# Moving VectorE's mask multiplications between other places of an attention half, with a second bank for the last mix and another order of weight loads

## The diff under test

Between the two tables of chunks, VectorE's gets two new places ahead of the keys of pairs 2 and 3 ("key2", "key3") and one ahead of the second query ("query1"); 11 chunks instead of 16 are masked before "rest", which takes the other 9. The last mix of the second half writes bank 0 instead of bank 1 and waits for the last query's bank instead of ScalarE's copy of the mix before it. The loads of the attention weights are issued in other places of the stream of chunks. After the second half, the two small copies `row_parts(1)` are written ahead of `choose(1)` instead of behind it.

```diff
-DVE_AHEAD = {"start": 1, "norm": 3, "clip0": 0, "scan0": 1, "clip1": 0, "scan1": 0, "first": 1, "pair0": 2,
-             "pair1": 1, "pair2": 3, "pair3": 4}
+DVE_AHEAD = {"start": 1, "norm": 3, "clip0": 0, "scan0": 1, "clip1": 0, "scan1": 0, "query1": 1, "first": 0,
+             "key2": 1, "pair0": 1, "key3": 2, "pair1": 0, "pair2": 2, "pair3": 0}
...
+        def mix_bank(i):
+
+            return bank[0 if i == 2 * HP - 1 else 1]
...
-                if n == NCH - 1:
+                if n == NCH:
                     sp.dma_start(wa_sb[:], w_a).then_inc(wa_in, 16)
+                if n == NCH + 2:
                     sp.dma_start(wqkv_sb[:, 2 * INNER:3 * INNER], w_qkv[:, 2 * INNER:3 * INNER]).then_inc(wv_in, 16)
-                if n == NCH:
+                if n == NCH + 1:
                     sp.dma_start(wqkv_sb[:, 0:2 * INNER], w_qkv[:, 0:2 * INNER]).then_inc(wqk_in, 16)
+                if n == NCH + 7:
                     sp.dma_start(wout_sb[:], w_out.rearrange("(c p) d -> p c d", p=P)).then_inc(wout_in, 16)
...
-                    nc.scalar.activation(aoT[:, hp, :], bank[1], ACT.Copy).then_inc(ao_done, 1)
+                    nc.scalar.activation(aoT[:, hp, :], mix_bank(i), ACT.Copy).then_inc(ao_done, 1)
...
                 scaled_query(0)
                 scaled_key(1)
+                after("query1")
                 scaled_query(1)
                 after("first")
...
                     mask_scores(hp)
                     if hp + 2 < HP:
+                        after(f"key{hp + 2}")
                         scaled_key(hp + 2)
                         scaled_query(hp + 2)
                     after(f"pair{hp}")
...
+            dve.wait_ge(scale2_done, 2)
+            row_parts(1)
             choose(1)
-            row_parts(1)
             probability(1)
...
+                    elif i == 2 * HP - 1:
+                        pe.wait_ge(q_done, i + 1)
                     else:
                         pe.wait_ge(ao_done, i)
                     pe.wait_ge(att_done, i + 1)
...
-                            mm = nc.tensor.matmul(bank[1][odd * DH:(odd + 1) * DH, t], vv_both[:, g, h * DH:(h + 1) * DH],
+                            mm = nc.tensor.matmul(mix_bank(i)[odd * DH:(odd + 1) * DH, t], vv_both[:, g, h * DH:(h + 1) * DH],
```

## What the kernel has to compute

```python
# 1. masked projection: x (64, 5000), weight (16, 5000, 128), mask (5000, 128)
h = einsum('bg,egp->bep', x, weight * mask) + bias            # (64, 16, 128)
# 2. attention over the 16 positions of each sample, 8 heads of 64, on layernorm(h), then RMS norm
q, k, v = split(x @ w_qkv + b_qkv);  a = sigmoid(x @ w_a + b_a)
a_cum = exp(cumsum(log(clip(a, 1e-10, 1)), axis=-2))
sim = (q * SCALE * a_cum) @ (k / max(a_cum, 1e-8)).T          # no softmax
h = h + (where(causal_mask, 0, sim) @ v) @ w_out + b_out
# 3. mixture of experts on layernorm(h): top-1 route, one FFN of 128-512-128 per token
h = h + prob_max * expert_ffn[argmax(softmax(xt @ Ws + bs))](xt)
```

## The kernel as it stood

| what | value |
|---|---|
| time, median of 3 runs | 227.76 us (227.4 to 227.95) |
| the profiled execution's own time | 229.26 us, span 227.2 us |
| TensorE busy, mean granted clock | 185.8 us (82% of the span), 0.977 |
| VectorE busy | 173.3 us (76%) |
| ScalarE busy | 61.2 us (27%) |
| chain that ended last, by engine | PE 43%, DVE 25%, DMA 16%, issue 6% |
| its largest line | VectorE's mask multiplication L689, 18% |
| DMA rate in the slice from 56.8 to 62.5 us | 418 GB/s |
| last matmul of the second half's sums ends | 137.97 us |

### Profiler output for the unedited kernel

One profiled execution on the slowest core, in us unless ns is written; L12 is line 12 of the kernel. 1 busy time (PEld: TensorE's weight loads), 2 busy tenths in 40 slices (PEclk: granted clock), 3 DMA queues, 4 the chain that ended last, 5 costly groups with the idle time before them and its releaser, 6 DMA issues.

```text
span 227.2 us, 3927 instructions
## 1 busy us (share of the span) xinstructions
PE 185.8 (82%) x1465; PEld 92.2 (41%) x1465; DVE 173.3 (76%) x281; ACT 61.2 (27%) x141; POOL 42.3 (19%) x69
## 2 busy tenths in 40 slices
PE   0079674679889999999989899999998696999980
PEld 0012111121212432345533136325787344999970
DVE  0447879999997999788999975697774774788730
ACT  1000000000001429721110002669521402766640
POOL 7970000000000110000000001010005250366651
PEclk9999799999999999999999999999999799999996
DMA  7899999999999999999989705960000012320000
GB/s 176 315 404 420 423 427 417 423 423 418 418 385 418 417 414 409 422 418 295 421 304 388 303 0 169 420 247 3 3 4 27 24 48 63 78 76 26 15 25 0
DMA packets 13006, 57.28 MB, mean 252 GB/s; under 512 B 2656, under 2 KB 5378, under 8 KB 7740
## 3 DMA queue, kind: packets, MB, share of 16 engines
q1 hardware_dynamic: 10964, 54.85, 61.6%
q0 software_dynamic: 1088, 2.12, 2.7%
q10 hardware_dynamic: 936, 0.08, 0.3%
HBM read 52.47 MB, written 5.02 MB: 253 GB/s over the span
## 4 chain that ended last, share of the span: by engine, by line
PE 43%; DVE 25%; DMA 16%; issue 6%; SPq 3%; ACT 2%; POOL 2%; DVEq 0%; POOLq 0%
DVE ring L689 18%; DMA ring<-in_w_main 9%; PE bank L1033 7%; PE bank L1277 6%; PE bank L1287 6%; DMA ring<-in_w_rest 5%; PE bank L1163 4%; PE bank L1084 3%; PE bank L1130 3%; PE bank L1170 2%; PE bank L1192 2%; PE bank L1210 2%; PE bank L1147 2%; PE bank L1140 2%; SPq L391 1%
## 5 line engine op out<-in xcount | busy, mean ns | idle before, releaser
L1033 PE MATMUL bank<-ring,xT 128*64 128x512 f32 (+1 forms) x320 | 82.4, 643 | 26.8 <-DVE ring L689 15.5
L689 DVE TENSOR_TENSOR ring<-ring,maskt 128x2048 f32<-128x2048 f32 (+1 forms) x39 | 85.3, 2230 | 9.7 <-DMA ring<-in_w_main 9.5
L1033 PEld LDWEIGHTS bank<-ring,xT 128*64 128x64 f32 (+1 forms) x320 | 21.3, 143 | 80.2 <-DVE ring L689 40.5
L560 ACT ACTIVATE hraw<-bank 128x512 f32<-128x512 f32 x2 | 1.2, 597 | 86.2 <-DVE stats L693 86.2
L516 POOL DMA_DIRECT2D h_rows<-hraw x4 | 2.4, 606 | 115.8 <-ACT hraw L560 115.8
L526 POOL DMA_INDIRECT out_tower<-kraw,ks x15 | 16.8, 1123 | 20.3 <-DVE kraw L1001 12.0
L652 ACT ACTIVATE cum<-bank,att 128x128 f32<-128x128 f32 x60 | 17.1, 368 | 8.4 <-PE bank L1277 8.3
L1277 PE MATMUL bank<-gl,att 128*128 128x128 f32 x120 | 16.2, 278 | 0.8 <-ACT gl L642 0.6
L1277 PEld LDWEIGHTS bank<-gl,att 128*128 128x128 f32 x120 | 14.6, 192 | 1.6 <-ACT gl L642 1.1
L509 POOL DMA_INDIRECT sorted_rows<-rows,slot_i x8 | 7.8, 970 | 28.9 <-DVE slot_i L775 27.1
L1041 PE MATMUL bank<-restart,ones_bf 128*128 128x512 bf16 x42 | 11.2, 417 | 0.0
(11 more groups left out here) (158 smaller groups left out, 220.7 us busy)
## 6 DMA issues: line engine op xcount, KB each, us to landing
ring<-in_w_main SPq DMA_DIRECT2D x38, 1024.0 KB, 13.0
sorted_rows<-zero_rows SPq DMA_DIRECT2D x4, 726.0 KB, 16.2
ring<-in_w1b SPq DMA_DIRECT2D x1, 2064.0 KB, 8.4
ring<-in_w SPq DMA_DIRECT2D x1, 2048.0 KB, 13.0
maskt<-in_m_main SPq DMA_DIRECT2D x3, 512.0 KB, 14.1
xT<-in_x_t SPq DMA_DIRECT2D x1, 1248.0 KB
ring<-in_w_main SPq DMA_DIRECT2D x2, 512.0 KB
ks<-sorted_rows SPq DMA_DIRECT2D x15, 66.0 KB, 1.8
```

The costliest lines, as they stand in the source:

```text
L689: nc.vector.tensor_tensor(v[:, r:r + step], v[:, r:r + step], m, ALU.mult).then_inc(masked, 1)
L1033: mm = nc.tensor.matmul(sums(half)[s * B:(s + 1) * B, :], xT[0:k, t, :], v[0:k, i, s * NU:(s + 1) * NU, :], start=(t == GT - 1), stop=(t = ...
```

## Forecast, written ahead of the run

VectorE's masking was taken as the limit in the first half's attention, so its idle time counted. Terms 3.1 + 0.7 + 0.1 + 0.2 = 4.1 us off 227.76 gave 223.7 us, range 222.4 to 225.6.

## Measured

The edit saved 1.7% of the run time.

| what | before | after |
|---|---|---|
| time, median of 4 runs each | 227.85 us (227.40 to 229.44) | 224.12 us (223.92 to 224.44) |
| ratio after / before, 95% interval | | 0.9829, 0.9804 to 0.9854 |
| span of the profiled execution | 227.2 us | 222.2 us |
| start of the first half's statistics | 71.58 us | 70.14 us |
| start of the second half's statistics | 138.08 us | 133.39 us |

A forecast was written before the change was run, and what follows sets the result against it.

The forecast's parts named there:

- VectorE, at 2.2 us a chunk against TensorE's 1.78, sets the pace there: First half's attention: VectorE masking second-half chunks is the limit, TensorE waits for masks, so VectorE's idle time counts.
- 3.1 us from chunks put into the three gaps: First half's attention: landed chunks fill VectorE's idle 1.35, 0.71 and 1.00 us; all 3.1 us reach the second half's sums.
- 0.7 us from loading the weights later: Second half's first chunk: gate and value weights loaded behind it let it land earlier, removing VectorE's 0.79 us wait, about 0.7.
- 0.1 us from the last mix's own bank: Second half's last mix: gains only 0.1 us, since it also needs masked scores ending at 169.08 us; it began at 169.22.
- 0.2 us from writing the two row copies ahead of the routing: Routing after the second half: two copies of about 0.2 us each leave the path, ranks' matmuls may be waited for; 0.2 net.

## Review

### Why the prediction was right, and which of its terms missed

The main cause of the 3.9 us is VectorE's idle time in the stretch where it masks the second half's chunks between the stages of the first half's attention. VectorE had idled 1.35 us for the second query and 0.71 and 1.00 us for two keys, while chunks that had already landed stood behind them in its written order. With chunks put ahead of these three places the stretch between the two halves' statistics, which open each half's layernorm, went from 66.50 to 63.25 us. The new order alone, without any other part of the change, gave 63.32 us and 224.82 us in all, against 227.62 for the kernel before (ratio 0.9882, 0.9815 to 0.9948).

- **VectorE, at 2.2 us a chunk against TensorE's 1.78, sets the pace there: right.** Moving one masked pair of scores a chunk earlier, with VectorE's idle time left as it was, removed TensorE's 0.90 us wait ahead of its fourth mix (the matmuls of masked scores with the values) and changed nothing in the stretch (66.55 us): TensorE waited for the next masks instead. Putting only the second query's chunk back behind it brought back 1.31 us of VectorE's idle time and 1.39 us of the stretch. That an idle place holds everything behind it follows from the order of the instructions: the chunk that ran next needed no wait for its DMA, and it started only after the query. The Trainium skill, in "TensorE: Matmul & The Clock Gate" (section "Architectural detail: the array is 16× 32×32, not 1× 128×128"), says that VectorE's queue is a strict FIFO; the 1.31 us in front of a ready chunk agree.
- **3.1 us from chunks put into the three gaps: right in sum, not in each step.** 3.25 us were measured between the traces of before and after, and 3.18 with the order alone. TensorE ran seven of its last eight chunks at 1.77 us each where 1.78 had been forecast; the eighth still waited. It reached these eight 1.57 us earlier behind the first statistics, where 1.1 had been forecast, and gained 1.68 us in them, where the sum leaves 2.0. The gaps can't be read as fixed prices either: with the chunks put back behind the two keys alone, in the new order, VectorE idled 2.35 + 1.01 us there, not 0.71 + 1.00, and the stretch grew by 3.38 us, to 66.63. In that run TensorE's clock had fallen as well, so its 3.38 us are not VectorE's alone.
- **0.7 us from loading the weights later: wrong.** The step that failed is the reading of one wait of 0.79 us, in one trace, as a cost of every execution. With the loads in the old places VectorE's wait for the second half's first chunk was 0.41 us in one further trace and absent in another; with the new places it was absent in all four traces. The new places alone measured a ratio of 1.0009 (0.9982 to 1.0035), which leaves room for 0.4 us at most. The profiled execution of before lay 1.4 us above the median, and most of that is lost around this wait: 1.32 us between 29.9 us and the first statistics, of which 0.79 show as the one wait. That the new places avert it in all executions is likely but not shown.
- **0.1 us from the last mix's own bank: nothing.** The mix no longer waits for ScalarE's copy, but it starts 0.14 us behind the masked scores before and 0.15 us after. The 0.1 us that the prediction read between the end of the scores and the start of the mix is there without the copy too: the mix starts 31.14 us behind the second half's statistics before and 31.13 after.
- **0.2 us from writing the two row copies ahead of the routing: 0.1.** They no longer stand between the logits and the ranks, but they hold up VectorE's first instruction on the logits by 0.1 us, and 0.23 us of waiting for the ranks' matmuls came to light behind them.

The forecast of 223.7 us lies 0.4 us under the measured 224.12, and that it is so near is in part luck. Of its 4.1 us about 0.9 did not come. What the traces show of the change, 3.25 and 0.1 us, makes some 3.4 us, at the low end of the measured 3.3 to 4.5. For the remaining 0.5 us between that and 3.9 no run shows a cause; the spread of the runs alone can hold it.

### What to carry to other kernels

Where one engine has both a steady stream of ready work and a few dependent operations, and its stream sets the pace, every microsecond it idles in front of an operand is lost at the end, so put a piece of the stream ahead of each operand that is late. Here pieces of 2.2 and 4.4 us, ahead of operands that had been 0.7 to 1.4 us late, brought the stretch to where TensorE, too, has no idle time left, so more of the same can gain little there. Read the gap from the order you mean to run, not from the old one: each piece moved shifts the next gap. And before a wait at a DMA's end is counted as gain, look for it in a second trace of the same kernel.

### What the runs showed of the hardware

With the chunks put back behind the two keys, TensorE's clock fell at a short wait. TensorE had been busy without a gap from 106.0 to 108.8 us, at a granted clock of 1.00, the level of 2.4 GHz. It was idle from 108.8 to 111.16 us, and from 111.1 to 113.0 us the granted clock was 0.50, the level of 1.2 GHz: the same 32 matmuls of a mix took 1.98 us instead of 1.15. The Trainium skill names these two levels in "TensorE: Matmul & The Clock Gate" (section "Part 1: The HAM clock gate (the "warmup" mystery)") and says that idling leads to the lower; this trace agrees, with 2.35 us of idle time ahead of it. So in this run a late mask cost TensorE more than the wait itself: the next three chunks, too, took 5.94 us instead of 5.32.

The clock also fell to 0.50 in the routing behind the second half, in the traces of all seven kernels run here, but not always at the same place. In the kernel before TensorE was busy there for 1.08 and then 0.63 of 2 us each, and the clock was 0.50 in the 2 us after that. In the runs with the new places of the weight loads alone and with one pair's scores masked a chunk earlier it had fallen already at the second half's logits, whose matmuls took 1.34 and 1.60 us there and 1.06 us in the other five. Both edits act ahead of the second half's statistics, more than 38 us earlier, and no run shows that they cause it.
